# Moving the sums for nodes without edges from the attention loop into the two convolutions of a graph network

## The chip, the cores and the metric

One core of a Trainium2 chip runs the whole program. The metric is the device time of one execution in microseconds; for several runs it is their median.

## The reference

A graph of 50,000 nodes with 128 features and 25,000 edges, sorted by the node at which they end. Every node has one of three types, every edge one of four relations. Two layers follow each other, each with a normalization and a relu ahead of it and the sum with its input behind it:

```
h = relu(layernorm(x));  x = x + hgt(h)
  k, q, v = projections of h by node type;  att = <q[dst], k[src] @ rel_att> * rel_pri / sqrt(d)
  alpha = softmax of att over the edges that end at a node;  agg = sum of alpha * (v[src] @ rel_msg)
  res = a * (gelu(agg) @ Wa[type] + ba[type]) + (1 - a) * h;  out = layernorm(res) * g[type] + b[type]
h = relu(layernorm(x));  x = x + conv2(conv1(h))
  conv(h) = relu(in_deg^-1/2 * sum over edges of (h * out_deg^-1/2)[src] @ W + b)
```

At a node at which no edge ends, both convolutions see an empty sum. Its output row is then `x1 + relu(b2)`, with `x1` the result of the first layer. These rows need no gather.

## The kernel before

Edges are worked on in 196 tiles of 128 (ET); nodes in 391 tiles of 128 (NT), taken in 98 groups of up to four (NGR, NJ = 4). `ta` is a table in device memory with the rows of x1: first a row for the end of each run of edges (EP rows), then one for each node.

The stages follow each other in time: preparation to some 272 us, the attention loop to about 1235, the softmax to 1310, the edge stage (aggregation, output projection, normalization) to 1597, the first convolution to 1917, the second to the end.

**Attention loop** (L867 to L1266). In each of 208 steps (STEPS = ET + 12) every engine works on several tiles at fixed offsets, in the order in which its lines are written. Edges and nodes are worked on side by side: one step takes one edge tile and two node tiles. The names that matter here:

- GpSimd: two indirect gathers L891 of the rows at both ends of the edges into `xsd`; a copy L898 of small columns; the sum L906, `not_ = nx1 + rb2_all` (x1 of two node tiles plus relu(b2), by default the output row); in every second step L915 and L920, the reciprocal root of the variances for four node tiles (`nrs`), for which VectorE's moments must be there (`mv1_done`).
- SP: loads of node rows and of masks, the store L971 of `not_` to `out`, the store L976 of x1 to `ta`.
- TensorE: node terms L1080 (`cp`) and gates and shifts L1091 (`gb`), the projections by type L1101 to L1110 (with `hs`, the transposed rows, and `hm`, these times a type mask), the transposes L1119 into `hT` (PSUM), L1128 for the types, L1152 (`km`), the relation products L1165 (`relp`).
- VectorE: L1217 (`kvm`: the relation products times the relation masks; in its order it stands first in a step and waits for `c_ready`, `gb_ready` and `rel_ready`), L1226, the node normalization L1235 to L1256, and last in a step L1264, the type mask product `hm = hs * mask`.
- ScalarE: the copy L1044 of `hT` to `hs`, L1051 of the transposed types, and others.

`hT`, and the transposed types, lie in one PSUM bank (`front`).

**First convolution** (`first_convolution`). GpSimd gathers 196 tiles of x1 rows (L1725) into a ring of 28, each against the transpose of 28 tiles before. VectorE makes the moments, ScalarE the normalized rows (four tiles at a time, L1754), TensorE the transpose L1764, VectorE a scan over the edges L1799 (the segment sum), TensorE the product L1770 into `pm`, VectorE the result L1816, SP stores it to `t1`. The first gather waits for the index conversions L1775 and L1776 on VectorE.

**Second convolution** (`second_convolution`). GpSimd gathers 196 tiles from `t1` (L1854) into a ring of 28, then, behind all gathers in its queue, scatters 196 result tiles to `out` (L1859), each against `res_ready`. SP reloads x1 rows (`rx`, ring of 14, L1870). ScalarE scales (L1876), TensorE transposes (L1885), VectorE scans (L1905), TensorE multiplies (L1891), VectorE finishes (L1910, L1914). Transposes run up to four tiles ahead of the scans, results lie three tiles behind them. A scattered row replaces the default row which L971 stored in the attention loop.

Of the kernel before, what the change touches and what calls it, by code (L numbers as in the profile page):

```python
# [13 lines left out]
P = 128  # L14
D = 128
# [57 lines left out]
def hgt_then_graphconv(nc, x, src, dst, edge_type, node_type, Wk, bk, Wq, bq, Wv, bv, Wa, ba, rel_pri, rel_att,  # L73
                       rel_msg, skip, ln_g, ln_b, W1, b1, W2, b2, out):
    top = ExitStack()
    with top, nc.allow_non_contiguous_dma(reason="small parameter and index lists"):
# [713 lines left out]
        with ExitStack() as ctx:  # L790
# [24 lines left out]
            not_ = [lb(f"not{b}", [P, NJ, D], F32) for b in range(2)]  # L815
# [31 lines left out]
            not_out = [ls(f"not_out{b}") for b in range(2)]  # L847
# [3 lines left out]
            y_done, x1_step, x1_done, not_done = ls("ny_done"), ls("nx1_step"), ls("nx1_done"), ls("not_done")  # L851
# [14 lines left out]
            with nc.Block() as block:  # L866
                @block.gpsimd  # L867
                def _(pool):
# [13 lines left out]
                    for s in range(STEPS):  # L882
# [16 lines left out]
                        u = s - 6  # L899
                        if on(u):  # L900
                            g, j0 = u // 2, u % 2 * 2
                            js = slice(j0, j0 + len(tiles_of(u)))
                            pool.wait_ge(x1_done, u + 1)
                            if g >= 2 and j0 == 0:
                                pool.wait_ge(not_out[g % 2], g // 2 * 16)
# [17 lines left out]
                def _(sp):  # L923
# [11 lines left out]
                    for s in range(STEPS):  # L935
# [30 lines left out]
                        g = (s - 9) // 2  # L966
                        if s % 2 == 1 and og(g):
                            n0, j = g * NJ * P, jn(g)
# [10 lines left out]
                    for b in range(2):  # L979
                        sp.wait_ge(not_out[b], 16 * (NGR // 2))  # L980
# [82 lines left out]
                def _(pe):  # L1063
# [3 lines left out]
                    for s in range(STEPS):  # L1067
# [102 lines left out]
                def _(dve):  # L1170
# [34 lines left out]
                    for s in range(STEPS):  # L1205
# [22 lines left out]
                        if on(a):  # L1228
# [457 lines left out]
        keep = sb("keep", [P, EP], BF16)  # L1686
        idx = sb("idx", [P, 2, ET], I32)

        def first_convolution():
            with ExitStack() as ctx:  # L1690
# [18 lines left out]
                pm = lp("pm", [P, 4, 512], F32)  # L1709
                idx_ready, eps_set = ls("idx_ready"), ls("eps_set")  # L1710
                got = [ls(f"got{u}") for u in range(RW1)]
# [6 lines left out]
                with nc.Block() as block:  # L1718
# [11 lines left out]
                    def _(sp):  # L1730
                        for n in range(ET + LAG):
# [215 lines left out]
```

## Time and profile before

| | us |
|---|---|
| median of 3 runs | 2471.91 (2470.94 to 2475.38) |
| profiled execution, own time | 2476.46 |
| its span in the trace | 2474.7 |
| busy, TensorE / VectorE / ScalarE / GpSimd | 1576.2 / 1739.0 / 1176.5 / 1621.5 |

The page shows busy shares of 64% for TensorE, 70% for VectorE, 48% for ScalarE and 66% for GpSimd. These are averages over stages with different limits. In the timeline a row is: start, duration, engine, line, operation, output and inputs with their shapes, and in brackets how long the engine stood idle before it and what released it. A matmul's end is modelled. In the groups by line the last part is the sum of such idle times.

### The profile page before, as it was taken

How to read it: one execution, taken by the hardware profiler on the slowest of the kernel's cores; microseconds unless marked ns; L12 is line 12 of the kernel's file. 1: busy time of each engine (PE TensorE's matmuls, PEld its weight loads, DVE VectorE, ACT ScalarE, POOL GpSimd, SP SyncE). 2: the span in 40 equal slices, each digit the busy share in tenths (PEclk: the TensorE clock that was granted, in tenths of full speed). 3: DMA queues.
4: the chain of work that ended last, by engine and by line, in shares of the span. 5: the costliest groups of instructions: out<-in, count | busy, mean ns of one | idle time of the engine just before them, and what ended most of it. 6: DMA issues, size and time to landing. Idle time of an engine off the chain costs nothing. (4 is left out here: it accounts for less than half of the span.)

```text
span 2474.7 us, 51072 instructions
## 1 busy us (share of the span) xinstructions
PE 1576.2 (64%) x14080; PEld 1161.1 (47%) x14080; DVE 1739.0 (70%) x5827; ACT 1176.5 (48%) x3585; POOL 1621.5 (66%) x1813
## 2 busy tenths in 40 slices
PE   5810299989898989999819999524455276741110
PEld 1200277777777777777606777423344144420000
DVE  7999588788888888888778999647778266641110
ACT  6910377777777777777525666313333222210000
POOL 0058788887788787878406677566662666677774
PEclk9965599999999999999959999856556555555555
DMA  7469566666666666666414665323433344431110
GB/s 177 114 198 329 179 167 161 155 166 165 164 167 164 165 165 161 170 157 167 118 28 130 167 172 166 103 75 111 115 109 97 72 95 90 90 76 48 45 40 26
DMA packets 422979, 325.80 MB, mean 132 GB/s; under 512 B 70831, under 2 KB 377362, under 8 KB 419732
## 3 DMA queue, kind: packets, MB, share of 16 engines
q1 hardware_dynamic: 386480, 230.75, 33.9%
q0 software_dynamic: 31360, 63.55, 12.5%
q10 hardware_dynamic: 4882, 28.42, 2.9%
q8 instruction: 118, 1.93, 0.3%
q14 instruction: 139, 1.14, 0.2%
HBM read 193.31 MB, written 132.49 MB: 132 GB/s over the span
## 5 line engine op out<-in xcount | busy, mean ns | idle before, releaser
L891 POOL DMA_INDIRECT att_xsd<-xt,ends_i x392 | 420.5, 1073 | 95.6 <-issue 91.9
L1217 DVE TENSOR_TENSOR att_kvm<-att_rel,att_rel_in 128x1024 f32<-128x1024 f32 x196 | 239.9, 1224 | 164.5 <-PE att_rel L1091 139.9
L1891 PE MATMUL conv_pm<-w,conv_sT 128*128 128x128 f32 x392 | 154.8, 498 | 294.0 <-issue 253.8
L1905 DVE TENSOR_TENSOR_SCAN conv_sT<-keep,conv_sT,conv_pT 128x128 f32<-128x128 bf16 x195 | 92.7, 475 | 285.4 <-DMA t<-conv_res 187.6
L1891 PEld LDWEIGHTS conv_pm<-w,conv_sT 128*128 128x128 f32 x392 | 98.6, 312 | 369.7 <-issue 314.9
L1854 POOL DMA_INDIRECT conv_row<-t,idx x196 | 185.1, 944 | 130.3 <-issue 49.7
L1725 POOL DMA_INDIRECT conv_row<-ta,idx x196 | 185.2, 945 | 111.2 <-issue 62.6
L1107 PE MATMUL att_proj<-att_hm,w_kv 128*128 128x128 f32 x1568 | 241.2, 276 | 0.4 <-issue 0.4
L1859 POOL DMA_INDIRECT out_dram<-conv_res,out_i x196 | 193.0, 985 | 59.8 <-issue 59.5
L906 POOL TENSOR_TENSOR att_not<-att_nx,rb_all 128x256 f32<-128x256 f32 x196 | 169.6, 865 | 86.7 <-DVE att_nx L1256 53.2
L1107 PEld LDWEIGHTS att_proj<-att_hm,w_kv 128*128 128x128 f32 x1568 | 208.4, 193 | 0.5 <-issue 0.5
L1010 ACT ACTIVATE att_nhb<-att_nxr 128x128 f32<-128x128 f32 x391 | 168.7, 478 | 32.3 <-DMA att_noh<-node_hot 32.3
L1876 ACT ACTIVATE conv_row<-conv_row,ats 128x128 f32<-128x128 f32 x196 | 78.5, 401 | 211.7 <-DMA conv_row<-t,idx 167.3
L1495 POOL TENSOR_TENSOR edge_glm<-edge_gl,edge_mask 128x1536 f32<-128x1536 f32 (+1 forms) x56 | 156.0, 2786 | 27.8 <-ACT edge_gl L1517 21.0
L1764 PE MATMUL conv_pT<-ident,conv_row 128*128 128x128 f32 x196 | 80.5, 412 | 141.9 <-issue 81.2
L1020 ACT ACTIVATE att_hh<-att_xsd 128x128 f32<-128x128 f32 x392 | 169.0, 477 | 0.0
L1058 ACT ACTIVATE att_nx<-att_nx,att_nnm,att_nrs 128x128 f32<-128x128 f32 x391 | 168.7, 478 | 0.0
L1165 PEld LDWEIGHTS att_rel<-att_kvs,rel_w 32*128 32x128 f32 x3136 | 109.7, 185 | 124.7 <-issue 83.9
L1165 PE MATMUL att_rel<-att_kvs,rel_w 32*128 32x128 f32 x3136 | 142.8, 295 | 37.8 <-issue 26.1
L1152 PE MATMUL att_km<-att_kvm,att_fold 128*32 128x256 f32 x1568 | 126.5, 387 | 51.0 <-ACT msg_all L1027 28.3
L1105 PE MATMUL att_proj<-att_hs,w_kv 128*128 128x128 f32 x784 | 153.5, 277 | 0.1
L1027 ACT ACTIVATE msg_all<-att_km 128x128 f32<-128x128 f32 x196 | 54.3, 277 | 199.1 <-issue 107.3
(273 smaller groups left out, 4921.7 us busy)
## 6 DMA issues: line engine op xcount, KB each, us to landing
xt<-xr ACTq DMA_DIRECT2D x23, 1173.0 KB
att_nxr<-xt SPq DMA_DIRECT2D x97, 262.0 KB
att_mask_in_t<-type_row SPq DMA_DIRECT2D x196, 128.0 KB
ta<-att_nx SPq DMA_DIRECT2D x97, 256.0 KB
out_dram<-att_not SPq DMA_DIRECT2D x97, 256.0 KB
xr<-in_x_dram SPq DMA_DIRECT2D x20, 1088.0 KB
xd_rows<-att_xsd SPq DMA_DIRECT2D x196, 65.5 KB
edge_xr<-xd_rows SPq DMA_DIRECT2D x28, 458.5 KB
```

The costliest lines, as they stand in the source:

```text
L891: pool.indirect_dma_start(out=xsd[:, v, k, :], out_offset=None, in_=xt, in_offset=bass.IndirectOffsetOnAxis(ap=ends_i[:, n, k:k + 1], axis ...
L906: pool.tensor_tensor(not_[g % 2][:, js], nx1[g % RB][:, js], rb2_all[:].rearrange("p (o d) -> p o d", o=1).to_broadcast([P, len(tiles_of(u ...
L1010: m = nc.scalar.activation(nhb[:, u % 2, i], nxr[g % RN][:, j, 0:D], ACT.Relu, bias=nxr[g % RN][:, j, C_NA:C_NA + 1], scale=nxr[g % RN][:, ...
L1020: nc.scalar.activation(hh[:, w, e], xsd[:, v, e, 0:D], ACT.Relu, bias=xsd[:, v, e, C_NMR:C_NMR + 1], scale=xsd[:, v, e, C_RSTD:C_RSTD + 1] ...
L1058: m = nc.scalar.activation(nx1[g % RB][:, j], nx1[g % RB][:, j], ACT.Identity, bias=nnm[g % 2][:, j:j + 1], scale=nrs[g % 2][:, j:j + 1])
L1107: nc.tensor.matmul(kvc[:, e], w_kv[:, t, e], hm[:, w, 0, t - 1], start=False, stop=False)
L1165: m = nc.tensor.matmul(relp[:, i, e], rel_e[rows].rearrange("p r f -> p (r f)"), kvs[rows, k % 2, e], start=True, stop=True)
L1217: dve.tensor_tensor(kvm[:, w], relp, rel_in[:, v, BLOCKS[k % RT]:BLOCKS[k % RT] + 1].rearrange("p (o q) e -> p o q e", o=1).to_broadcast([ ...
L1725: pool.indirect_dma_start(out=row[:, n % RW1, :], out_offset=None, in_=ta, in_offset=bass.IndirectOffsetOnAxis(ap=idx[:, 0, n:n + 1], axis ...
L1854: pool.indirect_dma_start(out=row[:, n % RW2, :], out_offset=None, in_=t1, in_offset=bass.IndirectOffsetOnAxis(ap=idx[:, 1, n:n + 1], axis ...
L1859: pool.indirect_dma_start(out=out, out_offset=bass.IndirectOffsetOnAxis(ap=out_i[:, k:k + 1], axis=0), in_=res[:, k, :], in_offset=None, b ...
L1891: nc.tensor.matmul(pm[:, k % DEEP, 0:D], sT[:, k % R], w_2[:], start=True, stop=True).then_inc(m_ready, 1)
```

## The change

In the attention loop the sums L906, their tiles `not_`, the stores L971 and their semaphores go. VectorE's mask product reads `hT` in PSUM rather than `hs`, waits for the types copy of ScalarE as well (`types_out`), and TensorE's transposes wait for the mask product of the tile before.

The default rows are made in the convolutions, 49 groups in each. For each group SP loads 256 KB of x1 rows from `ta` (`base_load`, two buffers), TensorE adds them and relu(b2) up in PSUM (`base_sum`: identity times the rows in fp32, plus a bf16 product that restores relu(b2) from three bf16 parts), ScalarE copies the sum to SBUF (`base_copy`), SP stores 256 KB to `out` (`base_store`). The PSUM for it comes from `pm`, which has three buffers rather than four in both convolutions. TensorE's sum stands ahead of the transpose of every fourth tile, ScalarE's copy behind its fourth. At the start of the first convolution VectorE makes the three parts of relu(b2). In the second, GpSimd waits ahead of its first scatter for `based`, which SP sets when all stores have landed.

```diff
@@ attention loop, GpSimd
-                            pool.tensor_tensor(not_[g % 2][:, js], nx1[g % RB][:, js],
-                                               rb2_all[:].rearrange("p (o d) -> p o d", o=1).to_broadcast([P, len(tiles_of(u)), D]),
-                                               ALU.add).then_inc(not_done, 1)
@@ attention loop, SP
-                            sp.wait_ge(not_done, 2 * g + 2)
-                            rows = (min(N, n0 + j * P) - n0) // j
-                            sp.dma_start(out[n0:n0 + rows * j].rearrange("(p j) d -> p j d", j=j), not_[g % 2][0:rows, 0:j]).then_inc(not_out[g % 2], 16)
@@ attention loop, TensorE
                             if k >= 1:
                                 pe.wait_ge(hs_ready, k)
+                                pe.wait_ge(hm_ready, k)
@@ attention loop, VectorE
-                                dve.wait_ge(not_done, 2 * (g - RB) + 2)
...
                             dve.wait_ge(hs_ready, k + 1)
+                            dve.wait_ge(types_out, min(s - 1, ET))
...
-                            dve.tensor_tensor(hm[:, w], hs[:, w].rearrange("p e (o d) -> p e o d", o=1).to_broadcast([P, 2, OTHERS, P]),
+                            dve.tensor_tensor(hm[:, w], hT.rearrange("p e (o d) -> p e o d", o=1).to_broadcast([P, 2, OTHERS, P]),
@@ both convolutions
+        def base_load(sp, g, summed, first, base_here):
+            n0, j, _ = base_rows(g)
+            i = g - first
+            if i >= BB:
+                sp.wait_ge(summed, i - BB + 1)
+            sp.dma_start(base_in[i % BB][:, 0:j], ta[EP + n0:EP + n0 + j * P].rearrange("(p j) d -> p j d", p=P)).then_inc(base_here[i % BB], 16)
...
+        def base_sum(pe, psum, g, summed, copied, first, base_here):
+            _, j, _ = base_rows(g)
+            i = g - first
+            pe.wait_ge(base_here[i % BB], i // BB * 16 + 16)
+            if i >= 1:
+                pe.wait_ge(copied, i)
+            nc.tensor.matmul(psum[:, 0:j], ident[:], base_in[i % BB][:, 0:j], start=True, stop=False)
+            nc.tensor.matmul(psum[:, 0:j], parts_sum[:], rb2_parts[:].rearrange("p (o d) -> p o d", o=1).to_broadcast([P, j, D]),
+                             start=False, stop=True).then_inc(summed, 1)
...
+            nc.scalar.activation(base_out[i % BB][:, 0:j], psum[:, 0:j], ACT.Copy).then_inc(copied, 1)
@@ first convolution
-                pm = lp("pm", [P, 4, 512], F32)
+                PM = 3
+                pm = lp("pm", [P, PM, 512], F32)
+                base_ps = lp("base_ps", [P, NJ, D], F32)
...
+                            if k >= 0 and k % B == 0 and k // B + BB < HALF_BASE:
+                                base_load(sp, k // B + BB, summed, 0, base_here)
+                            if k >= 0 and k % B == B - 1:
+                                base_store(sp, k // B, copied, 0, base_gone)
...
+                            base_copy(act, base_ps, b, summed, copied, 0, base_gone)
...
+                        pe.wait_ge(parts_set, 9)
                         for n in range(ET + 2):
+                            if n < ET and n % B == 0:
+                                base_sum(pe, base_ps, n // B, summed, copied, 0, base_here)
@@ second convolution, GpSimd
+                        pool.wait_ge(based, 1)
                         for k in range(ET):
                             pool.wait_ge(res_ready, k + 1)
@@ second convolution, SP
                             sp.dma_start(rx[:, n % R], ta[n * P:(n + 1) * P]).then_inc(x_in[n % R], 16)
+                            g = n // 4
+                            if n % 4 == 3 and g >= BB:
+                                base_load(sp, HALF_BASE + g, summed, HALF_BASE, base_here)
+                            if n % 4 == 3 and g >= 4:
+                                base_store(sp, HALF_BASE + g - 4, copied, HALF_BASE, base_gone)
+                        for g in range(HALF_BASE - 4, HALF_BASE):
+                            base_store(sp, HALF_BASE + g, copied, HALF_BASE, base_gone)
+                        for b in range(BB):
+                            sp.wait_ge(base_gone[b], 16 * ((HALF_BASE - b + BB - 1) // BB))
+                        sp.sem_inc(based, 1)
```

## Rows read from the trace of the kernel before

**Rows 1.** Busy us (count) of PE, PEld, DVE, ACT, POOL; clock, DMA

```profile
500.00:600.00 100.00, 90.11 (x1136) 74.03 (x1135) 81.67 (x241) 75.55 (x254) 80.10 (x106) 1.00 0.66 164
1650.00:1700.00 50.00, 22.02 (x98) 18.42 (x98) 37.69 (x188) 15.86 (x41) 31.87 (x34) 0.60 0.38 107
2050.00:2100.00 50.00, 35.86 (x108) 21.75 (x108) 33.74 (x108) 14.21 (x36) 33.44 (x36) 0.50 0.43 94
```

**Rows 2.** Groups by line, 320 to 1200 us: busy, mean ns, idle before

```profile
L1217 DVE TENSOR_TENSOR att_kvm<-att_rel,att_rel_in 128x1024 f32<-128x1024 f32 x184 | 225.2, 1224 | 155.5 <-PE att_rel L1091 134.4 <-remote 20.7 <-PE att_rel L1080 0.4
...
L906 POOL TENSOR_TENSOR att_not<-att_nx,rb_all 128x256 f32<-128x256 f32 x184 | 160.0, 869 | 70.1 <-DVE att_nx L1256 41.3 <-DMA out_dram<-att_not 28.4 <-issue 0.4
```

**Rows 3.** Line L1217 alone, from its 316.6 to 1204.2 us

```profile
L1217 DVE TENSOR_TENSOR att_kvm<-att_rel,att_rel_in x186: 1210/1224/1227, 316.6 to 1204.2; 128x1024 f32<-128x1024 f32 x186
```

**Rows 4.** Timeline, two steps of the attention loop: start us, us, engine, line

```profile
804.80 1.11 POOL L906 TENSOR_TENSOR att_not<-att_nx,rb_all 128x256 f32<-128x256 f32 x1 [0.57 <-DVE att_nx L1256]
...
805.55 1.22 DVE L1217 TENSOR_TENSOR att_kvm<-att_rel,att_rel_in 128x1024 f32<-128x1024 f32 x1 [0.23 <-PE att_rel L1091]
...
805.88 0.23 POOL L915 TENSOR_SCALAR att_nve<-att_nmv 128x4 f32<-128x4 f32 x1
...
808.94 1.31 POOL L891 DMA_INDIRECT att_xsd<-xt,ends_i  x1 [0.30 <-issue]
...
809.30 0.38 PE L1091 MATMUL att_rel<-tab,att_noh 128*128 128x256 bf16 x2
...
810.79 1.23 DVE L1217 TENSOR_TENSOR att_kvm<-att_rel,att_rel_in 128x1024 f32<-128x1024 f32 x1 [1.36 <-PE att_rel L1091]
```

**Rows 5.** Timeline, last steps of the attention loop, without gathers

```profile
1214.98 0.69 DVE L1264 TENSOR_TENSOR att_hm<-att_hs,att_mask_in_t 128x512 f32<-128x512 f32 x1 [0.28 <-ACT att_hs L1044]
...
1215.97 1.22 DVE L1217 TENSOR_TENSOR att_kvm<-att_rel,att_rel_in 128x1024 f32<-128x1024 f32 x1 [0.30 <-PE att_rel L1091]
...
1218.71 0.73 POOL L906 TENSOR_TENSOR att_not<-att_nx,rb_all 128x256 f32<-128x256 f32 x1 [2.28 <-DVE att_nx L1256]
...
1219.01 0.98 DVE L1264 TENSOR_TENSOR att_hm<-att_hs,att_mask_in_t 128x512 f32<-128x512 f32 x1 [0.38 <-ACT att_hs L1044]
...
1220.14 1.22 DVE L1217 TENSOR_TENSOR att_kvm<-att_rel,att_rel_in 128x1024 f32<-128x1024 f32 x1 [0.15 <-PE att_rel L1091]
```

**Rows 6.** Timeline, a cycle of the attention loop with other gather times

```profile
1096.91 0.94 POOL L891 DMA_INDIRECT att_xsd<-xt,ends_i  x1 [0.30 <-issue]
...
1098.90 0.99 POOL L891 DMA_INDIRECT att_xsd<-xt,ends_i  x1 [0.16 <-issue]
1098.92 0.38 PE L1091 MATMUL att_rel<-tab,att_noh 128*128 128x256 bf16 x2
...
1099.56 1.22 DVE L1217 TENSOR_TENSOR att_kvm<-att_rel,att_rel_in 128x1024 f32<-128x1024 f32 x1
```

**Rows 7.** Timeline, TensorE in the edge stage, two passes of 512 columns

```profile
1377.46 1.10 PE L1566 MATMUL edge_pc<-edge_hb,ident 128*128 128x512 f32 x2
```

**Rows 8.** Groups by line, first convolution, 1650 to 1850 us

```profile
L1764 PE MATMUL conv_pT<-ident,conv_row 128*128 128x128 f32 x136 | 56.1, 412 | 84.2 <-ACT conv_row L1754 42.2 <-issue 42.0
```

**Rows 9.** Groups by line, second convolution, 1918 to 2198 us

```profile
L1854 POOL DMA_INDIRECT conv_row<-t,idx x196 | 185.1, 944 | 130.3 <-issue 49.7 <-DMA t<-conv_res 36.3 <-POOLq L116 35.2
...
L1914 DVE SCALAR_TENSOR_TENSOR conv_res<-conv_res,conv_rx 128x128 f32<-128x128 f32 x166 | 49.8, 300 | 19.2 <-issue 0.9
```

**Rows 10.** Timeline, second convolution, the end of a standstill

```profile
2059.90 0.48 DVE L1905 TENSOR_TENSOR_SCAN conv_sT<-keep,conv_sT,conv_pT 128x128 f32<-128x128 bf16 x1 [2.42 <-DMA ta<-att_nx]
...
2060.13 0.94 POOL L1854 DMA_INDIRECT conv_row<-t,idx  x1 [2.26 <-DMA t<-conv_res]
...
2060.94 0.47 DVE L1905 TENSOR_TENSOR_SCAN conv_sT<-keep,conv_sT,conv_pT 128x128 f32<-128x128 bf16 x1
```

**Rows 11.** Timeline, second convolution, beside the scatters

```profile
2206.54 0.48 DVE L1905 TENSOR_TENSOR_SCAN conv_sT<-keep,conv_sT,conv_pT 128x128 f32<-128x128 bf16 x1 [5.92 <-DMA t<-conv_res]
```

**Rows 12.** Groups of the page, the scatters

```profile
L1859 POOL DMA_INDIRECT out_dram<-conv_res,out_i x196 | 193.0, 985 | 59.8 <-issue 59.5
```

More of the change, by code:

```diff
@@ L1686, in hgt_then_graphconv, with base_rows, base_store, base_copy @@
         keep = sb("keep", [P, EP], BF16)
+        HALF_BASE = NGR // 2
+        BB = 2
         idx = sb("idx", [P, 2, ET], I32)
+        rb2_parts = sb("rb2_parts", [P, D], BF16)
+        parts_sum = sb("parts_sum", [P, P], BF16)
+        rest = sb("rest", [P, 2, D], F32)
+        base_in = [sb(f"base_in{b}", [P, NJ, D], F32) for b in range(BB)]
+        base_out = [sb(f"base_out{b}", [P, NJ, D], F32) for b in range(BB)]
+        def base_rows(g):
+            n0, j = g * NJ * P, min(NJ, NT - g * NJ)
+            return n0, j, (min(N, n0 + j * P) - n0) // j
+        def base_load(sp, g, summed, first, base_here):
[4 more added lines that the diff above has]
+            sp.dma_start(base_in[i % BB][:, 0:j], ta[EP + n0:EP + n0 + j * P].rearrange("(p j) d -> p j d", p=P)).then_inc(base_here[i % BB], 16)
+        def base_store(sp, g, copied, first, base_gone):
+            n0, j, rows = base_rows(g)
+            i = g - first
+            sp.wait_ge(copied, i + 1)
+            sp.dma_start(out[n0:n0 + rows * j].rearrange("(p j) d -> p j d", j=j), base_out[i % BB][0:rows, 0:j]).then_inc(base_gone[i % BB], 16)
+        def base_sum(pe, psum, g, summed, copied, first, base_here):
+            _, j, _ = base_rows(g)
+            i = g - first
+            pe.wait_ge(base_here[i % BB], i // BB * 16 + 16)
[4 more added lines that the diff above has]
+                             start=False, stop=True).then_inc(summed, 1)
+        def base_copy(act, psum, g, summed, copied, first, base_gone):
+            _, j, _ = base_rows(g)
+            i = g - first
+            act.wait_ge(summed, i + 1)
+            if i >= BB:
+                act.wait_ge(base_gone[i % BB], i // BB * 16)
+            nc.scalar.activation(base_out[i % BB][:, 0:j], psum[:, 0:j], ACT.Copy).then_inc(copied, 1)
         def first_convolution():
@@ L1730, in _ @@
                     def _(sp):
+                        for g in range(BB):
+                            base_load(sp, g, summed, 0, base_here)
                         for n in range(ET + LAG):
@@ L1774, in _ @@
                         dve.memset(eps[:], EPS).then_inc(eps_set, 1)
+                        dve.memset(parts_sum[:], 1.0 / BAND).then_inc(parts_set, 1)
+                        dve.memset(rb2_parts[:], 0.0).then_inc(parts_set, 1)
+                        dve.wait_ge(parts_set, 2)
+                        dve.tensor_copy(rb2_parts[0:3 * BAND], rb2_all[0:3 * BAND]).then_inc(parts_set, 1)
+                        dve.wait_ge(parts_set, 3)
+                        for r0 in (BAND, 2 * BAND):
+                            rows = slice(r0, r0 + BAND)
+                            dve.tensor_tensor(rest[rows, 0], rb2_all[rows], rb2_parts[rows], ALU.subtract).then_inc(parts_set, 1)
+                        dve.wait_ge(parts_set, 5)
+                        for r0 in (BAND, 2 * BAND):
+                            rows = slice(r0, r0 + BAND)
+                            dve.tensor_copy(rb2_parts[rows], rest[rows, 0]).then_inc(parts_set, 1)
+                        dve.wait_ge(parts_set, 7)
+                        rows = slice(2 * BAND, 3 * BAND)
+                        dve.tensor_tensor(rest[rows, 1], rest[rows, 0], rb2_parts[rows], ALU.subtract).then_inc(parts_set, 1)
+                        dve.wait_ge(parts_set, 8)
+                        dve.tensor_copy(rb2_parts[rows], rest[rows, 1]).then_inc(parts_set, 1)
                         dve.tensor_scalar(idx[:, 0], ats[:, :, 0, 2], float(EP + NP), None, ALU.min).then_inc(idx_ready, 1)
@@ L1839, in second_convolution @@
                 pT = lp("pT", [P, DEEP, 512], F32)
-                pm = lp("pm", [P, DEEP, 512], F32)
+                PM = 3
+                pm = lp("pm", [P, PM, 512], F32)
+                base_ps = lp("base_ps", [P, NJ, D], F32)
+                based = ls("based")
                 scaled = ls("scaled")
+                base_here = [ls(f"base_here{b}") for b in range(BB)]
+                base_gone = [ls(f"base_gone{b}") for b in range(BB)]
+                summed, copied = ls("summed"), ls("copied")
                 got = [ls(f"got{u}") for u in range(RW2)]
@@ L1866, in _ @@
                     def _(sp):
+                        for g in range(BB):
+                            base_load(sp, HALF_BASE + g, summed, HALF_BASE, base_here)
                         for n in range(ET):
@@ L1880, in _ @@
                         for n in range(ET + TO_PRODUCT):
+                            if n < ET and n % 4 == 0:
+                                base_sum(pe, base_ps, HALF_BASE + n // 4, summed, copied, HALF_BASE, base_here)
                             if n < ET:
```

41 lines of the change are left out of this document (18 added, 23 removed).

## The prediction

> **What bounds the kernel now.** I read first the table of stretches [rows 1], then groups by line in the attention loop [rows 2], then timelines. The loop takes some 960 of 2474.7 us, and no engine is full there: TensorE 90.1 of 100 us, VectorE 81.7, GpSimd 80.1. So what matters is the wait that ends last in each step. VectorE's longest idle group stands before L1217: 155.5 us for 184 steps, most of it put down to the matmul L1091 [rows 2].
>
> The timeline shows where [rows 4]. Steps alternate. L1217 starts at 805.55 after 0.23 us of idling, and at 810.79 after 1.36 us, although L1091 starts at 809.30 and its record lasts 0.38 us, to 809.68. VectorE is thus released 1.1 us after the recorded end. In that gap GpSimd issues its second gather, from 808.94 for 1.31 us. When the gathers are over, the wait before L1217 is 0.15 to 0.30 us, and the step from 1215.97 to 1220.14 takes 4.17 us, though GpSimd's sum L906 still runs there [rows 5]. The loop's mean between 316.6 and 1204.2 is 887.6/185 = 4.80 [rows 3]. So what is to be had is (4.80 - 4.2) x 196, about 115 us, and it hangs on where GpSimd's gathers lie, not on L906 as such.
>
> The convolutions are bound otherwise. In the first, no engine is full (VectorE 37.7 of 50 us), TensorE idles 84.2 us in 200 ahead of its transposes L1764 [rows 8], and its clock is granted at 0.60 on average, between its two levels, 1.2 and 2.4 GHz; in the second at 0.50, the lower one [rows 1]. There VectorE does runs of tiles at 1.04 us each (2059.90 to 2060.94), and between runs stands still, here 2.42 us, as does GpSimd, 2.26 us [rows 10]. After the gathers come 196 scatters at (193.0 + 59.8)/196 = 1.29 us, 252 us in all [rows 12]. While they run back to back the tiles crawl: VectorE idles 5.92 us before one scan [rows 11]. That crawl costs nothing now, since scatter k needs only result k.
>
> **The change part by part. Attention, the sums.** Out go 196 sums L906 (869 ns mean), the 70.1 us of waits before them, 28.4 of these on the output stores [rows 2], and 98 stores of 256 KB. None of that time lies on VectorE's path; the gain is indirect, as GpSimd starts its gathers earlier. L915 at 805.88 stands in GpSimd's queue behind the sum of 804.80, 1.11 us long, which itself had to wait 0.57 us; without that sum it starts some 1.4 us earlier, and so does the gather of 808.94, at about 807.5. The next pair, which has no sum ahead of it any more, follows at about 808.8 and 810.1. Against the recorded end of L1091, 809.68, the last three of the four gathers then lie at -2.2, -0.9 and +0.4 us; now one lies at -0.8, and the release comes at +1.1 [rows 4]. One cycle of this trace has nearly the new order: gathers at 1096.91 (-2.4) and 1098.90 (-0.4, running past the end of L1091 at 1099.30), and L1217 starts at 1099.56, a lag of 0.26 us [rows 6]. So the lag per two steps goes from 1.1 to somewhere between 0.1 (short steps) and 1.1; I take 0.6, which gains 98 x 0.5 = 49 us. Of the 115 us some 98 x 1.05 = 103 are this lag; the other 12 are longer steps, and I put them down to the waits on stores, which go: 11. Together -60. Ends: 0, if the lag goes with the number of gathers, 392 as before, and -115 if it vanishes. A loss of up to 10 isn't excluded, since the third gather now begins inside the gap.
>
> **Attention, the mask product.** L1264 reads PSUM in place of SBUF. It runs while TensorE makes the relation products, and L1217 after it still idles, 0.23 us in a short step [rows 4], so its length is free up to there: 0 us. In the row where L906 (from 1218.71) lies beside it, it takes 0.98 us, without 0.69 [rows 5]. The Trainium skill (SBUF — State Buffer, "Who interferes with whom") says that a VectorE instruction with two SBUF inputs contends with a GpSimd instruction that reads SBUF, and one with at most one does not. 0.98 against 0.69 agrees; by that rule the new form is safe from GpSimd, and the sum stays, since the time is free. The Trainium skill (VectorE: DVE Perf Modes, "The TRN2 errata — SBUF-src ops pay a fixed extra latency per instruction") speaks against the edit: its table gives a PSUM source 62 cycles more. No row here shows the new form; if it were on the path, that would be, as an estimate from that page, 13 us in 196 steps. New waits: VectorE's, for the types copy of ScalarE, which in the timeline ends before the product starts in both kinds of step; queued behind it is the next L1217, which waits longer. TensorE's transposes wait for the product of the step before, done by then. Both 0.
>
> **First convolution.** Nine linked small VectorE operations go ahead of the index conversion for which GpSimd's first gather waits: about 0.2 us each, +2. Per four tiles come a load and a store of 256 KB on SP's queue between the row stores, a sum on TensorE and a ScalarE copy. The sum: two fp32 passes of 512 columns took 1.10 us as a pair with the clock at its upper level [rows 7]; with a bf16 pass of 512 columns on top, and at the lower level, it is at most about 3.4 (twice 1.7), at least 1.1; I take 2.2. TensorE idles 84.2/34 = 2.5 us per four tiles before L1764 [rows 8], and the sum stands exactly there: 0 if it and its load fit, (3.4 - 2.5) x 49 = 45 if not. The copy has room (ScalarE 15.9 of 50 us [rows 1]). One pm buffer less leaves TensorE less lead. Together +10, from 2 to 45.
>
> **Second convolution, gathers.** The same per four tiles. In a run TensorE is close behind VectorE's 1.04 us; of the 4.2 us per four tiles I reckon 0.8 free, so a sum of 2.2 adds 1.4: x 49 = 69 us if the pauses stay as they are, 0 if they shrink by as much, since GpSimd, held back by the ring of 28 rows, then pauses oftener and shorter. I take +25.
>
> **Second convolution, the wait `based`.** All scatters, the first at the head of GpSimd's queue, now wait until the last base row is stored. At 2198 there are 166 of 196 results [rows 9]. The last base load stands on SP behind the last reload of x1 rows, which needs result 182; its sum stands ahead of transpose 192; then copy and store. With GpSimd idle the tiles run as in a run now, 1.04 to 1.4 us: 22 tiles to transpose 192 are 23 to 31 us, sum 2.2, copy under 1, store landing about 3. So the first scatter starts 27 to 40 us later, and all 252 us of scatters with it: +33. Nothing hides it; what hid these tiles was the scatters.
>
> **Sum.** -60 + 10 + 25 + 33 = +8 on the profiled execution's own 2476.46 gives 2484.5. That execution lies 4.55 above the median of the runs, 2471.91; on their scale: 2480.
>
> **The rivals.** (A, the other side: faster.) The lag before L1217 vanishes, because with 2 us of rest per two steps GpSimd's gathers no longer hold TensorE's signals back: -115, while the convolutions cost some 50. It decides from a lag under 0.25 us. For it: the last steps [rows 5] and the cycle of 1099.56 [rows 6]. Against: the number of gathers is the same, and four in a row are closer to the convolutions, where long standstills occur [rows 10]. Result 2476.5 - 65 = 2411.5, as a median 2407. (B) The sums leave GpSimd but TensorE's signals stay as late, so only the 11 us go: -11 + 68 = +57, 2529 as a median; for it, that no wait of VectorE's names GpSimd. (C) The crawl goes on while GpSimd waits at `based`: some 25 tiles at 5.92 + 1.1 us or more are 175 and up, against 33: 2630 or later. Against it: after GpSimd's pause in the gathers tiles run at 1.04 us at once [rows 10].
>
> **How the numbers follow.** Forecast 0.44, A 0.30, B 0.21, C 0.05. The forecast's own range is 2445 to 2520, by its unknowns (attention 25 to 80, convolutions 45 to 100). The range over the cases is 2395 to 2565, which leaves out C, A's lower end and B's upper one. A measurement of this kernel tells 0.2%, 5 us, from no change. Faster: A and a fifth of the forecast's case, 0.39. Same: 0.10. Slower: the rest, 0.51.
>
> **What would show it.** Attention: the wait before L1217 in long steps (1.36 now) near 0.8 and the loop's end some 60 us earlier; if it is unchanged, B; if under 0.5, A. The new waits should not appear as releasers of VectorE or TensorE. First convolution: some 295 us from first to last gather. Second: the gathers take 280 to 305 us, then a gap of 27 to 40 us on GpSimd before the first scatter, with VectorE scans at 1.0 to 1.5 us in it, then 252 us of scatters with TensorE and VectorE silent. It would be wrong most of all if the lag follows something other than the place of the gathers, or if the sums raise TensorE's clock to the upper level in the convolutions and so pay for themselves.

## The result and the profile after

The changed kernel takes 2861.08 us (median of eight runs, 2853.25 to 2871.23) against 2472.6: 1.156 of the time before, with an interval of 1.154 to 1.159. The forecast was 2480 us with a range of 2395 to 2565. The profiled execution took 2854.15 us, its span is 2852.4.

First the stretches of the changed kernel, to be laid beside [rows 1]: busy us and counts of TensorE, its weight loads, VectorE, ScalarE and GpSimd, then granted clock, DMA share, GB/s. The first lies in the attention loop, the second in the first convolution, the third in the second.

```profile
500.00:600.00 100.00, 84.79 (x941) 67.05 (x944) 69.50 (x203) 63.64 (x208) 49.39 (x68) 0.95 0.45 109
1840.00:1890.00 50.00, 33.65 (x125) 21.08 (x125) 37.54 (x184) 19.81 (x49) 32.02 (x34) 0.79 0.68 196
2300.00:2350.00 50.00, 25.56 (x77) 15.55 (x78) 19.24 (x60) 10.54 (x30) 18.85 (x20) 0.67 0.45 109
```

In the attention loop GpSimd falls from 80.1 to 49.4 of 100 us, as the change promises, and VectorE from 81.7 to 69.5 with it: it does less in the same time. The first convolution keeps its pace (VectorE 37.5 against 37.7 of 50). The second loses its own: 19.2 against 33.7.

Where the 378 us of the two spans come from is read from the first and last start of a few lines (L1217 is L1198 now, the gathers are L1755 and L1919, the scatters L1925). These are the lines by source of the changed kernel: duration min/median/max in ns, first and last start in us.

```profile
L1198 DVE TENSOR_TENSOR att_kvm<-att_rel,att_rel_in x196: 1211/1225/1227, 302.8 to 1421.2; 128x1024 f32<-128x1024 f32 x196
L1755 POOL DMA_INDIRECT conv_row<-ta,idx x196: 938/944/1108, 1790.5 to 2078.0; - x196
L1919 POOL DMA_INDIRECT conv_row<-t,idx x196: 938/944/1062, 2118.6 to 2535.0; - x196
L1925 POOL DMA_INDIRECT out_dram<-conv_res,out_i x196: 982/982/1021, 2589.6 to 2840.6; - x196
```

And the same lines of the kernel before:

```profile
L1217 DVE TENSOR_TENSOR att_kvm<-att_rel,att_rel_in x196: 1209/1224/1227, 303.2 to 1231.2; 128x1024 f32<-128x1024 f32 x196
L1725 POOL DMA_INDIRECT conv_row<-ta,idx x196: 938/945/1109, 1597.9 to 1882.2; - x196
L1854 POOL DMA_INDIRECT conv_row<-t,idx x196: 939/945/954, 1918.4 to 2197.6; - x196
L1859 POOL DMA_INDIRECT out_dram<-conv_res,out_i x196: 982/982/1043, 2198.8 to 2450.3; - x196
```

| stretch | before | after | difference | forecast |
|---|---|---|---|---|
| start to the end of the attention loop (last L1217) | 1231.2 | 1421.2 | +190.0 | -60 |
| from there to the first convolution's first gather | 366.7 | 369.3 | +2.6 | +2 |
| first convolution, first to last gather | 284.3 | 287.5 | +3.2 | +8 |
| to the second convolution's first gather | 36.2 | 40.6 | +4.4 | 0 |
| second convolution, first to last gather | 279.2 | 416.4 | +137.2 | +25 |
| last gather to first scatter | 1.2 | 54.6 | +53.4 | +33 |
| scatters and the end | 275.9 | 262.8 | -13.1 | 0 |

So two stages miss by far, the attention loop with the wrong sign, and one is too small by 20 us. The timeline of the changed attention loop shows the new step; it answers to [rows 4].

```profile
808.16 1.22 DVE L1198 TENSOR_TENSOR att_kvm<-att_rel,att_rel_in 128x1024 f32<-128x1024 f32 x1 [0.28 <-PE att_rel L1071]
...
808.78 1.11 POOL L889 DMA_INDIRECT att_xsd<-xt,ends_i  x1 [0.20 <-ACT att_hh L1000]
...
810.08 0.39 PE L1100 MATMUL att_front<-ident,att_hh 128*128 128x128 f32 x2
...
810.19 0.94 POOL L889 DMA_INDIRECT att_xsd<-xt,ends_i  x1 [0.30 <-issue]
...
811.63 0.98 POOL L889 DMA_INDIRECT att_xsd<-xt,ends_i  x1 [0.16 <-issue]
811.75 0.39 ACT L1024 ACTIVATE att_hs<-att_front 128x256 f32<-128x256 f32 x1 [0.92 <-PE att_front L1100]
...
811.90 0.38 PE L1071 MATMUL att_rel<-tab,att_noh 128*128 128x256 bf16 x2
...
812.91 0.95 POOL L889 DMA_INDIRECT att_xsd<-xt,ends_i  x1 [0.30 <-issue]
...
814.12 0.36 PE L1085 MATMUL att_proj<-att_hs,w_kv 128*128 128x128 f32 x1 [0.50 <-issue]
...
815.18 1.23 DVE L1198 TENSOR_TENSOR att_kvm<-att_rel,att_rel_in 128x1024 f32<-128x1024 f32 x1 [2.12 <-remote]
```

The four gathers stand in a row, as forecast. But the transposes L1100, over at 810.47, are seen by ScalarE at 811.75 only, and the gates L1071, over at 812.28, by VectorE at 815.18: 2.9 us late, 1.3 after the end of the fourth gather (813.86). (`remote` is what the profile writes when it finds no instruction that ended shortly before the signal came.) In between TensorE's own matmuls come one by one with gaps, though they wait for nothing that is named. The step takes 7.02 us in place of 5.24; the next takes 4.2 as before. In other slow steps it is the gates' matmul itself that comes late: in the one that ends at 722.49 it ends 5.24 us after the step's start rather than 4.12, and the lag is 1.8.

### The profile page after: what moved, and what is told of

The parts are those of the page before. It is cut to its first block and busy times, and to the rows that moved or that the text cites. A ratio compares the mean times of both kernels' runs of the same rounds, so it can differ in the third digit from the quotient of the medians.

```text
span 2852.4 us, 52157 instructions
## 1 busy us (share of the span) xinstructions
PE 1776.1 (62%) x14374; PEld 1249.2 (44%) x14374; DVE 1742.7 (61%) x5836; ACT 1226.4 (43%) x3683; POOL 1437.7 (50%) x1617
## 5 line engine op out<-in xcount | busy, mean ns | idle before, releaser
L889 POOL DMA_INDIRECT att_xsd<-xt,ends_i x392 | 389.9, 995 | 95.7 <-issue 76.9
L1198 DVE TENSOR_TENSOR att_kvm<-att_rel,att_rel_in 128x1024 f32<-128x1024 f32 x196 | 240.0, 1225 | 245.8 <-remote 158.9
L1919 POOL DMA_INDIRECT conv_row<-t,idx x196 | 185.1, 944 | 271.8 <-PE conv_pT L1967 189.9
L1701 PE MATMUL conv_base_ps<-base_in,ident 128*128 128x512 f32 x196 | 165.9, 942 | 216.1 <-ACT base_out L1711 177.1
L1087 PE MATMUL att_proj<-att_hm,w_kv 128*128 128x128 f32 x1568 | 264.5, 292 | 23.9 <-issue 23.8
L1925 POOL DMA_INDIRECT out_dram<-conv_res,out_i x196 | 192.6, 983 | 113.1 <-issue 57.9
L1087 PEld LDWEIGHTS att_proj<-att_hm,w_kv 128*128 128x128 f32 x1568 | 227.8, 207 | 37.6 <-issue 37.6
L1755 POOL DMA_INDIRECT conv_row<-ta,idx x196 | 185.1, 944 | 116.9 <-issue 49.9
L903 POOL TENSOR_SCALAR att_nve<-att_nmv 128x4 f32<-128x4 f32 x98 | 29.9, 305 | 403.3 <-DVE att_nmv L1168 403.3
L1711 ACT ACTIVATE base_out<-conv_base_ps 128x512 f32<-128x512 f32 x98 | 57.5, 587 | 391.0 <-DMA out_dram<-base_out 340.5
L1245 DVE TENSOR_TENSOR att_hm<-att_front,att_mask_in_t 128x512 f32<-128x512 f32 x196 | 134.6, 687 | 113.8 <-issue 84.4
L1085 PE MATMUL att_proj<-att_hs,w_kv 128*128 128x128 f32 x784 | 169.3, 294 | 32.2 <-issue 32.0
L1083 PE MATMUL att_proj<-att_hm,w_q 128*128 128x128 f32 x784 | 139.0, 290 | 17.3 <-issue 16.0
L1085 PEld LDWEIGHTS att_proj<-att_hs,w_kv 128*128 128x128 f32 x784 | 130.9, 206 | 40.0 <-issue 39.5
```

The source lines that it names most:

```text
L889: pool.indirect_dma_start(out=xsd[:, v, k, :], out_offset=None, in_=xt, in_offset=bass.IndirectOffsetOnAxis(ap=ends_i[:, n, k:k + 1], axis ...
L1085: nc.tensor.matmul(kvc[:, e], w_kv[:, 0, e], hs[:, w, 0], start=False, stop=False)
L1087: nc.tensor.matmul(kvc[:, e], w_kv[:, t, e], hm[:, w, 0, t - 1], start=False, stop=False)
L1198: dve.tensor_tensor(kvm[:, w], relp, rel_in[:, v, BLOCKS[k % RT]:BLOCKS[k % RT] + 1].rearrange("p (o q) e -> p o q e", o=1).to_broadcast([ ...
L1701: nc.tensor.matmul(psum[:, 0:j], ident[:], base_in[i % BB][:, 0:j], start=True, stop=False)
L1755: pool.indirect_dma_start(out=row[:, n % RW1, :], out_offset=None, in_=ta, in_offset=bass.IndirectOffsetOnAxis(ap=idx[:, 0, n:n + 1], axis ...
```

## The experiments

**The sums alone, and the mask product alone.** Both halves of the attention change were put into the kernel before by themselves.

```diff
 # sums_out
-                            pool.tensor_tensor(not_[g % 2][:, js], ...).then_inc(not_done, 1)
-                            sp.dma_start(out[n0:n0 + rows * j]..., not_[g % 2][0:rows, 0:j]).then_inc(not_out[g % 2], 16)
 # mask_psum
+                                pe.wait_ge(hm_ready, k)
+                            dve.wait_ge(types_out, min(s - 1, ET))
-                            dve.tensor_tensor(hm[:, w], hs[:, w]...
+                            dve.tensor_tensor(hm[:, w], hT...
```

> The kernel before with the sums L906, their stores and their waits taken out of the attention loop, and nothing else changed; the output rows of nodes at which no edge ends are not written. From the first to the last L1217 the loop took 928 us before and 1118 after the change. Theory 1 (the order of the gathers): without the sum between the two pairs GpSimd issues four gathers in a row, and TensorE's signals and matmuls are held up until they are through; the loop takes about 1118 us here too, the whole kernel about 2472 + 190 = 2660. Theory 2 (the mask product: reading PSUM, or its two new waits, made the steps longer): the loop stays at 928 us or falls towards 830.

> The kernel before with the mask product reading PSUM and the two new waits, nothing else. Theory 1: loop 928 us, whole kernel within 10 us of 2472. Theory 2: loop about 1118, whole kernel about 2660.

Measured (one run each, here and wherever no interval is given): 2665.33 us without the sums, the loop from 304.1 to 1422.6 (1118.5 us); 2476.78 us with the mask product alone, the loop from 300.3 to 1231.9 (931.6). The kernel before took 2473.57 on that chip. So taking the sums and their stores out does the whole damage of the attention loop, and the mask product does nothing to the time. The row of the slow step without the sums:

```profile
649.79 1.35 POOL L891 DMA_INDIRECT att_xsd<-xt,ends_i  x1 [0.16 <-issue]
649.99 0.38 PE L1073 MATMUL att_rel<-tab,att_noh 128*128 128x256 bf16 x2
651.44 0.94 POOL L891 DMA_INDIRECT att_xsd<-xt,ends_i  x1 [0.30 <-issue]
...
653.34 1.23 DVE L1199 TENSOR_TENSOR att_kvm<-att_rel,att_rel_in 128x1024 f32<-128x1024 f32 x1 [3.04 <-remote]
```

**The sum put back, and its wait alone.** Into the changed kernel went GpSimd's sum, into a scratch tile; or only the wait that stood ahead of it.

```diff
 # sums_kept: both lines; wait_kept: the wait alone
+                            pool.wait_ge(x1_done, u + 1)
+                            pool.tensor_tensor(spare[:, 0:n], nx1[g % RB][:, j0:j0 + n], rb2_all..., ALU.add).then_inc(spare_done, 1)
```

> The changed kernel with GpSimd's sum back at its place in the attention loop, into a scratch tile that is not stored. Theory 1: the gathers stand in pairs again, the loop takes about 928 us, the whole kernel 2861 - 190 = 2670. Theory 2: the loop stays at about 1118 us, the whole kernel at 2861.

> The changed kernel with only the wait of the removed sum put back on GpSimd (for the normalized x1 rows of VectorE), without the sum. If it is the place of the gathers in VectorE's step that counts, the wait does nearly all of it, as the second pair then starts after VectorE's L1236: the loop takes 930 to 990 us (1118 in the changed kernel, 937 with the sum). If it is GpSimd's rest between gathers, measured in work of its own, the loop stays above 1050. Whole kernel 2670 to 2735, or above 2790.

Measured: 2682.95 us with the sum, loop 303.5 to 1240.8 (937.3); 2886.99 with the wait alone (on a chip on which the kernel before took 2493.67), loop 300.0 to 1435.8 (1135.8). The sum undoes nearly all of the loop's damage, without the stores; the wait does not. GpSimd's rows tell why. With the sum, in the kernel sums_kept:

```profile
668.35 1.12 POOL L891 DMA_INDIRECT att_xsd<-xt,ends_i  x1 [0.30 <-issue]
...
669.62 0.73 POOL L905 TENSOR_TENSOR att_spare<-att_nx,rb_all 128x256 f32<-128x256 f32 x1
...
670.52 0.99 POOL L891 DMA_INDIRECT att_xsd<-xt,ends_i  x1 [0.16 <-ACT att_hh L1011]
```

With the wait alone, in wait_kept:

```profile
661.50 0.94 POOL L889 DMA_INDIRECT att_xsd<-xt,ends_i  x1 [0.31 <-issue]
...
663.08 0.97 POOL L889 DMA_INDIRECT att_xsd<-xt,ends_i  x1 [0.23 <-issue]
```

At this place the wait was over before GpSimd came to it. Between the pairs lie 1.05 us with the sum (669.47 to 670.52) and 0.64 with the wait (662.44 to 663.08), 0.50 in the changed kernel (811.13 to 811.63). The wait thus moved the gathers by next to nothing, and wait_kept decides nothing about their place. In the longer gap the held-up signals mostly get through; power_first below has a step in which they do not.

**Plain loads for the gathers.** In the changed kernel SP loads 128 successive rows in the place of each gather of the attention loop; the rows are other ones, so the result belongs to other edge ends.

```diff
-                                pool.indirect_dma_start(out=xsd[:, v, k, :], in_=xt, in_offset=...).then_inc(got[v], 16)
+                                sp.dma_start(xsd[:, v, k, :], xt[(s + k * (ET - 1)) * P:(s + k * (ET - 1) + 1) * P]).then_inc(got[v], 16)
```

> The changed kernel with the 392 gathers of the attention loop replaced by as many plain loads of 128 successive rows, issued by SP: the same bytes into the same tiles, other rows, so that the result is that of other edge ends. What is open: whether the gathers hold TensorE's signals up because GpSimd makes their descriptors, or because of the transfers themselves. If it is GpSimd's making of them, the steps take about 4.2 us and the loop about 830 us (1118 in the changed kernel). If it is the transfers, the loop stays above 930.

Measured: 2597.67 us, loop 300.3 to 1151.3 (851.0), most steps 4.22 or 4.35 us. The waits before L1217 (L1196 here) fall to a quarter of the changed kernel's 245.8. First the changed kernel's row, then the wait here:

```profile
L1198 DVE TENSOR_TENSOR att_kvm<-att_rel,att_rel_in 128x1024 f32<-128x1024 f32 x196 | 240.0, 1225 | 245.8 <-remote 158.9
```

```profile
  PE att_rel L1069: 58.3, 165
```

As many bytes go into the same tiles, and most steps are held up by nothing. So it is GpSimd's indirect gathers that hold TensorE's signals, and not the arrival of these bytes. The plain loads differ from the gathers in the engine that issues them, in the queue and in the rows that they read, all at once; which of these counts is not separated.

**The place of the pairs.** Four kernels move the gathers by another wait on GpSimd: pairs_placed is the changed kernel with it, before_placed the kernel before, and pairs_late and split_gathers rest on placed_all, whose second convolution is described below.

```diff
 # pairs_placed, placed_all, before_placed
+                            if s >= 5:
+                                pool.wait_ge(hm_ready, s - 4)
 # pairs_late; split_gathers has also the wait above, ahead of the second gather
+                            if s >= 8:
+                                pool.wait_ge(kvm_ready, s - 7)
```

> The changed kernel with one wait more on GpSimd: the pair of gathers of a step starts when VectorE has finished the mask product of the step before, so that each pair lies where the harmless one lies in the kernel before (3.6 to 1.4 us ahead of the recorded end of the gate matmul). If place is what counts, every step takes about 4.2 us and the loop about 830 us, the whole kernel 2861 - 288 = 2573. If two gathers per step anywhere cost the 1 us per two steps that they cost before, the loop takes 928 us and the kernel 2671.

> The kernel before, sums kept in the attention loop, with the same wait for the gathers as in pairs_placed. GpSimd's work is 9.1 us per two steps, so the steps can't fall under 4.55 us on average. If the place of the gathers is what counts, the loop takes 890 to 928 us and the kernel 2435 to 2472; if not, or if the sums now come between VectorE and the power of the variances, it is as before or slower, up to 2550.

> The kernel placed_all with the pair of gathers released by VectorE's L1217 of the step before (its end) rather than by the mask product before that, 1.2 us later in the step. In pairs_placed the second gather covers the end of the projections (2.1 us after the start of L1217), whose signal is held up until some 0.95 us after that gather; every step takes 5.07 us. Here the second gather runs from 2.55 to 3.5 us after the start of L1217, between the projections' signal and that of the gates at 4.1. If a signal is held only when it is sent while the second gather is issued or up to 0.95 us after, steps take about 4.5 us, the loop 885. If any place costs about the same, they stay at 5.0 and the loop at 970.

> The kernel pairs_late with the second gather of a pair released by the mask product, so that no two gathers stand in a row. If it takes two in a row to hold a signal up, steps take 4.2 to 4.4 us and the loop 830 to 870. If each single gather holds signals up, more of them meet one: 5.0 us a step and more, the loop 970 to 1100.

Measured, in this order: 2717.92 us (loop 967.4), 2511.57 (950.8), 2511.79 (943.3) and 2557.92 (988.5); the kernel before took 2493.67 us beside the first two and 2477.15 beside the others, its loop 928.0 in the profile. No place tried was free, and none brought the 830 to 928 us that were expected if place were all. But the three that rest on the changed kernel have no sum in the loop, and it takes 943 to 988 us rather than 1118: pairs that are kept apart undo most of the damage without the sum. In pairs_late every second gap holds only a copy; here 2.05 us lie between two pairs, 1.85 of them idle:

```profile
643.12 1.16 POOL L891 DMA_INDIRECT att_xsd<-xt,ends_i  x1 [0.30 <-issue]
644.29 0.19 POOL L898 COPY ats<-att_xsd 128x6 f32<-128x6 f32 x1
646.33 0.97 POOL L891 DMA_INDIRECT att_xsd<-xt,ends_i  x1 [1.85 <-DVE att_kvm L1200]
```

In pairs_placed the gates come through at once, and another signal is late, that of the projections L1092 to ScalarE:

```profile
665.27 0.97 POOL L891 DMA_INDIRECT att_xsd<-xt,ends_i  x1 [2.55 <-DVE att_hm L1247]
...
666.55 0.94 POOL L891 DMA_INDIRECT att_xsd<-xt,ends_i  x1 [0.30 <-issue]
...
666.78 0.28 PE L1092 MATMUL att_proj<-att_typesT,bias 128*128 128x128 bf16 x2
...
668.44 0.38 ACT L1015 ACTIVATE att_kvs<-att_proj 128x256 f32<-128x256 f32 x1 [1.65 <-PE att_proj L1092]
```

It ends at 667.06 and arrives at 668.44, 0.95 us after the end of the second gather; most steps take some 5.1 us. In split_gathers the power L912 pushes the first gather back in every second step, so that two stand in a row there after all; most of those steps take 5.9 us, the ones with the gathers apart 4.22. So it is no test of single gathers throughout.

What the place of a pair does by itself is shown by a step of mask_psum, where no other pair is near:

```profile
564.16 1.11 POOL L891 DMA_INDIRECT att_xsd<-xt,ends_i  x1 [0.20 <-issue]
...
564.51 0.38 PE L1091 MATMUL att_rel<-tab,att_noh 128*128 128x256 bf16 x2
...
565.57 0.95 POOL L891 DMA_INDIRECT att_xsd<-xt,ends_i  x1 [0.30 <-issue]
...
567.03 1.22 DVE L1218 TENSOR_TENSOR att_kvm<-att_rel,att_rel_in 128x1024 f32<-128x1024 f32 x1 [2.40 <-remote]
```

This pair starts 0.73 us ahead of the end of the gates (564.89) and ends 1.63 after it, close to where the second pair of the changed kernel lies (0.65 ahead, 1.58 after). The release comes 2.1 us after the gates' end, where it is 2.9 in the changed kernel and 1.1 in [rows 4], whose pair ends 0.57 us after the gates. Another step of mask_psum, with its pair from 915.29 to 917.65, gives 2.4. So of the 1.8 us by which the lag grew, 1.0 to 1.3 come from the later place and the rest from the other pair just ahead, as far as these two steps tell.

**The stores of the second convolution.**

```diff
-                            if n % 4 == 3 and g >= 4:
-                                base_store(sp, HALF_BASE + g - 4, copied, HALF_BASE, base_gone)
+                            if n % 4 == 3 and g >= 2:
+                                base_store(sp, HALF_BASE + g - 2, copied, HALF_BASE, base_gone)
```

> The changed kernel with the stores of the second convolution asked for two groups of four tiles behind the reloads in place of four. Its gathers took 279 us before and 416 after. Theory a: ScalarE's copy, which has two buffers, waits for a store that SP asks for too late, and holds up its own next rows and TensorE's next sum; with the earlier store the gathers take 280 to 350 us (the sum of 2.26 us per four tiles may remain, 49 x 1.4 = 69). Theory b: TensorE's sum itself is the price; then the gathers stay at about 416. The wait ahead of the scatters stays either way, some 50 us. Whole kernel: 2725 to 2795 by a, 2861 by b.

Measured: 2694.78 us, 166 less than the changed kernel and below the range of theory a, as the wait ahead of the scatters shrank too. The gathers take 281.5 us (2117.3 to 2398.8), as before the change, and the first scatter follows 30.9 us after the last gather, 24 sooner. In the changed kernel the page's row of ScalarE's copy has the cause, and a row of its waits between 2120 and 2530 us has it for this stage:

```profile
L1711 ACT ACTIVATE base_out<-conv_base_ps 128x512 f32<-128x512 f32 x98 | 57.5, 587 | 391.0 <-DMA out_dram<-base_out 340.5
```

```profile
ACT base_out L1711 <- DMA out_dram<-base_out: 294.0, 35, 29.8
```

The copy of group i needs the store of group i - 2 to have landed. SP asks for that store behind the reload of tile 4i + 11, which waits for result 4i - 2. And ScalarE's next rows stand behind the copy, so that transpose 4i + 4 waits for a result only six or seven tiles back, and a store's landing in between. Then 9.6 us per four tiles is the pace here (416.4/49 = 8.5 on average):

```profile
2300.20 0.60 ACT L1711 ACTIVATE base_out<-conv_base_ps 128x512 f32<-128x512 f32 x1 [7.36 <-issue]
...
2300.94 2.05 PE L1701 MATMUL conv_base_ps<-base_in,ident 128*128 128x512 f32 x2 [3.72 <-ACT base_out L1711]
...
2303.20 0.42 PE L1967 MATMUL conv_pT<-ident,conv_row 128*128 128x128 f32 x1
...
2309.77 0.60 ACT L1711 ACTIVATE base_out<-conv_base_ps 128x512 f32<-128x512 f32 x1 [7.81 <-DMA out_dram<-base_out]
```

**All of it mended.** In placed_all the default rows of the second convolution are made in every third tile, the stores come two groups behind, and `based` is set at the reload of tile 165.

> The kernel pairs_placed with the second convolution's default rows made in every third tile rather than every fourth, the stores two groups behind, and the signal to GpSimd given at the reload of tile 165, so that it comes before the gathers end. The gathers of the second convolution should take 280 us and the first scatter follow within 5 us (31 us with the earlier store alone, 54 in the changed kernel). Sum: with a loop of 830 us, 2472 - 98 + 10 = 2385; with a loop of 928 us, 2482.

Measured: 2531.23 us, 1.015 of the time before (1.012 to 1.018). The gathers take 286.5 us, the first scatter starts 1.3 us after the last gather. From the last L1217 to the end of the span the kernel needs 1257.1 us (2530.2 - 1273.1), against 1243.5 before: so the default rows can be made in the convolutions for 14 us. What they free in the attention loop was had with no order of the gathers that was tried: the loop's 972 us here, and 943 in pairs_late, are still above the 928 before, and the 2385 to 2482 us expected were missed.

**A version that beats both.** In the kernel before, nothing moved but the order of two of GpSimd's steps.

```diff
 # GpSimd, every second step: L915 and the power L920 ahead of the sum L906
+                            pool.tensor_scalar(nve[:], ...); pool.tensor_tensor(nrs[b][:], nve[:], mh[:], ALU.pow)
                             pool.tensor_tensor(not_[g % 2][:, js], ...)
-                            pool.tensor_scalar(nve[:], ...); pool.tensor_tensor(nrs[b][:], nve[:], mh[:], ALU.pow)
```

> The kernel before with L915 and the power L920 of every second step ahead of the sum L906 on GpSimd, nothing else. The pair of gathers behind the power, which held the gates' signal up by 1.0 to 1.1 us, starts some 0.6 us earlier, and the two pairs still have a sum between them. If the release follows the pair's start (3.2 us after it in the kernel before), the lag of every second step falls to about 0.45 us and the loop from 928 to about 875 us, the kernel from 2472 to 2420. If the earlier pair now meets the signal of the projections, 2.1 us after the start of L1217, as in pairs_placed, nothing is gained or the loop grows up to 970, the kernel to 2515.

Measured: 2453.95 us, 0.990 of the time before (0.987 to 0.993), loop 300.5 to 1211.9 (911.4). That is a gain of 17 us in the loop where some 53 were expected; not every long step became shorter. Where one did, the pair behind the power starts earlier in the step, at 805.39 against a gate matmul that ends at 808.13, L1217 follows 0.51 us after that end, and the sums still keep the pairs apart:

```profile
803.27 1.25 POOL L910 TENSOR_TENSOR att_nrs<-att_nve,att_mh 128x4 f32<-128x4 f32 x1 [0.17 <-POOL att_nve L905]
...
804.50 0.71 POOL L918 TENSOR_TENSOR att_not<-att_nx,rb_all 128x256 f32<-128x256 f32 x1
...
805.39 1.11 POOL L891 DMA_INDIRECT att_xsd<-xt,ends_i  x1 [0.17 <-issue]
...
808.64 1.23 DVE L1217 TENSOR_TENSOR att_kvm<-att_rel,att_rel_in 128x1024 f32<-128x1024 f32 x1 [0.89 <-PE att_rel L1091]
```

A sum between two pairs is no guarantee. In another step of this kernel the gates' matmul ends at 629.65 and the pair before at 629.22, the sum and 1.09 us lie between it and the next pair, and L1217 is still released only behind that next pair:

```profile
629.42 0.73 POOL L918 TENSOR_TENSOR att_not<-att_nx,rb_all 128x256 f32<-128x256 f32 x1
...
630.31 0.99 POOL L891 DMA_INDIRECT att_xsd<-xt,ends_i  x1 [0.16 <-issue]
...
631.60 0.94 POOL L891 DMA_INDIRECT att_xsd<-xt,ends_i  x1 [0.30 <-issue]
...
633.27 1.23 DVE L1217 TENSOR_TENSOR att_kvm<-att_rel,att_rel_in 128x1024 f32<-128x1024 f32 x1 [3.87 <-remote]
```

## Why the prediction was wrong

**The gathers in the attention loop: the step that failed.** I took four gathers in a row to cost less than two pairs, because they would start earlier against the gates. They did start earlier and did stand in a row. But the gates' signal, sent while a pair is issued, comes through only after that pair's end (0.54 us in [rows 4], 1.3 here), and the second pair of the row now begins just ahead of the gates' end and ends 1.6 us after it. So the lag is 2.9 us where it was 1.1, not the 0.6 that the sum used. [Rows 4] hold this: the release at 810.79 follows the end of the second gather (810.25) by 0.54 us, and the forecast's own last gather, at +0.4, would end 1.3 us or more after the gates. By the two steps of mask_psum the greater part of the growth is this later place, and the rest the pair just ahead. The mechanism I named, that the lag hangs on where the gathers lie, was right in kind; its sign was read from one cycle, [rows 6], and read badly. Between the two gathers shown there stand two rows that I left out:

```profile
1097.87 0.19 POOL L898 COPY ats<-att_xsd 128x6 f32<-128x6 f32 x1
1098.02 0.72 POOL L906 TENSOR_TENSOR att_not<-att_nx,rb_all 128x256 f32<-128x256 f32 x1
```

That is the very sum that the change removes, and a gap of 1.05 us. The cycle showed the effect of gathers that are apart. The doubt in rival A, that four in a row are closer to the convolutions with their standstills [rows 10], pointed the right way, though no run shows that gathers cause those; no rival had a longer step of the attention loop than before, and the bound, "a loss of up to 10", had no row under it.

**The mask product and its waits**: 0 forecast; alone it leaves the loop at 931.6 us, against 928.0, so right within what one run tells. The Trainium skill (SBUF — State Buffer, "Who interferes with whom") was right for it too: the sum on GpSimd took up to 1150 ns before and at most 747 in mask_psum, where the product reads PSUM, and the product up to 1272 ns before and at most 693 there. By that rule contention went away, and the time did not move, as the product has room. The PSUM source costs the product next to nothing: the median goes from 682 to 684 ns in mask_psum and 690 in the changed kernel, 1.6 us in 196 steps at most, where the prediction's estimate was 13.

**First convolution**: +10 forecast, the rows of the table add up to +5.8 with the 2.6 ahead of it. TensorE's sum and its load fit into the idle time ahead of the transposes.

**Second convolution, gathers**: +25 forecast, +137.2 measured. TensorE's sum was sized well (2.26 us from 2300.94 to 2303.20, against 2.2) and with the store asked for earlier costs next to nothing (281.5 us against 279.2). The step that failed is the copy, which was taken to have room by ScalarE's busy time, without following its wait for a landed store back to the line of SP that asks for it.

**The wait `based`**: +33 forecast, +53.4 measured; 30.9 in store_early. The mechanism and, nearly, the count of tiles were right. The pace I took for them, 1.04 to 1.4 us, was not there in the changed kernel, as its tiles went in fours with a wait between: 20 scans from 2540.60 to 2582.85, 2.1 us each on average.

**Rivals.** A and B are both refuted by the loop's 1118 us. C is refuted as well: while GpSimd waits, scans within a group lie 1.04 us apart, as at 2587.00 and 2588.04, and the wait added 53 us, not 175.

## What to carry to other kernels

Time between two pairs of GpSimd's indirect DMAs can be what lets other engines' signals through, whether GpSimd works in it or idles; before work there is taken out, ask what will stand next to each other in that queue and against which signals it will lie. A cycle of the trace that seems to show the new order is evidence only if every row between its rows is looked at, above all the rows that the change removes. And a buffered store must be costed by its whole loop, from the wait for the free buffer to the line that asks for the store, not by the busy time of the engine that copies.

## What was not expected of the hardware

- GpSimd's indirect gathers delay what TensorE signals: by 1.1 us in the step of [rows 4], 2.1 and 2.4 for later pairs alone in mask_psum and 2.9 for two pairs 0.50 us apart, and in such a slow step TensorE's own matmuls come with gaps, 0.50 us ahead of the one at 814.12. As many plain loads by SP do not. A matmul's end is modelled, so the trace does not tell a late signal from a late matmul. What in the chip carries this is open; so is how long a gap must be, as 1.05 to 1.09 us let signals through in most steps and not in all, and gaps of that length without work were not tried.
- TensorE's granted clock rose in the convolutions with the added sums: 0.79 and 0.67 in the stretches above, against 0.60 and 0.50 [rows 1]. Neither stage became shorter by it (+3.2 and +137.2 us).
- From the start of the last scatter to the end of the program it was 11.8 us in the changed kernel (2840.6 to 2852.4) and 24.4 before. VectorE had ended by then in both, at 2593.2 and 2433.4. The reason is open.
